# Attention in a four-stage kernel: value products next to ones products, row-maximum pieces placed anew

**Profile.** How to read it: one execution, slowest core, us unless ns; L and a number is a source line. 1 busy time by engine, 2 the same in 40 slices (tenths; PEclk the granted TensorE clock), 3 DMA queues, 4 the chain that set the end, 5 groups by cost and what they waited for, 6 DMA issues and landing times. The chain is left out here.

```text
span 5040.3 us, 67426 instructions
## 1 busy us (share of the span) xinstructions
PE 4162.1 (83%) x19927; PEld 2531.8 (50%) x19927; DVE 3217.7 (64%) x5593; ACT 2247.2 (45%) x5080; POOL 1993.4 (40%) x968
## 2 busy tenths in 40 slices
PE   7999989989779997999955888888888888795661
PEld 3444434434367775566533555555555555583220
DVE  2554544535342223477787999999999999485114
ACT  1332323323232222345444777777777777431120
POOL 4331323312012221022235776776777677440320
PEclk8999999999889998999987999999999999897885
DMA  3211221121210012222215133132231311465997
GB/s 109 62 46 46 68 84 43 51 59 51 72 64 30 20 34 93 71 100 96 89 71 148 45 96 87 43 96 79 53 94 46 87 46 35 148 224 166 303 298 237
DMA packets 198529, 465.42 MB, mean 92 GB/s; under 512 B 21760, under 2 KB 23424, under 8 KB 197696
## 3 DMA queue, kind: packets, MB, share of 16 engines
q1 hardware_dynamic: 175728, 392.99, 24.8%
q0 software_dynamic: 18256, 60.19, 4.2%
q10 hardware_dynamic: 4224, 8.39, 0.4%
HBM read 282.95 MB, written 127.94 MB: 82 GB/s over the span
## 5 line engine op out<-in xcount | busy, mean ns | idle before, releaser
L1403 POOL TENSOR_TENSOR sc_hb<-sc_b_all,sc_w 128x2048 f32<-128x2048 f32 x256 | 1158.6, 4526 | 460.8 <-PE sc_turn L1485 390.6
L1435 ACT ACTIVATE sc_decay<-sc_dt,sc_a_neg 128x512 f32<-128x512 f32 x1024 | 713.6, 697 | 403.8 <-DVE sc_hs L1545 384.6
L1476 PE MATMUL sc_y_acc<-sc_hb,sc_ident 128*128 128x512 f32 x1024 | 577.2, 646 | 246.5 <-DVE sc_hb L1521 242.9
L1421 ACT ACTIVATE sc_h_T<-sc_turn,sc_c_col 128x128 f32<-128x128 f32 x2048 | 574.0, 361 | 9.4 <-PE sc_turn L1485 9.4
L1463 PE MATMUL sc_y_acc<-sc_ident,sc_h_T 128*128 128x128 f32 x4096 | 540.6, 275 | 0.0
L518 DVE CUSTOM_DVE_ANT_0 at_masked<-at_misc,at_mask 128x128 bf16<-128x128 f32 (+3 forms) x512 | 244.0, 490 | 410.7 <-PE at_misc L397 405.8
L1463 PEld LDWEIGHTS sc_y_acc<-sc_ident,sc_h_T 128*128 128x128 f32 x4096 | 497.9, 192 | 0.0
L342 ACT ACTIVATE at_probs<-at_sc_T 128x512 f32<-128x512 f32 (+3 forms) x768 | 319.6, 503 | 272.8 <-PE at_sc_T L428 218.3
L1485 PEld LDWEIGHTS sc_turn<-sc_ident,sc_hb 128*128 128x128 f32 x2048 | 238.9, 142 | 359.3 <-issue 188.7
L1521 DVE TENSOR_TENSOR sc_hb<-sc_hs,sc_c_all 128x512 f32<-128x512 f32 x512 | 390.0, 762 | 0.0
L1545 DVE TENSOR_TENSOR_SCAN sc_hs<-sc_decay,sc_state,sc_hb 128x512 f32<-128x512 f32 x256 | 362.5, 1416 | 0.0
(11 more groups left out here) (263 smaller groups left out, 7736.9 us busy)
## 6 DMA issues: line engine op xcount, KB each, us to landing
ex_w<-in_w SPq DMA_DIRECT2D x32, 1536.0 KB, 10.9
sc_b_all<-bc_d SPq DMA_DIRECT2D x32, 1024.0 KB, 15.7
ex_w<-in_w SPq DMA_DIRECT2D x32, 768.0 KB, 15.9
at_q_st<-at_high SPq DMA_DIRECT2D x128, 128.0 KB, 3.5
sz_d<-fr_sz SPq DMA_DIRECT2D x64, 256.0 KB, 2.0
xs_d<-fr_xs SPq DMA_DIRECT2D x64, 256.0 KB, 2.0
dt_d<-fr_soft SPq DMA_DIRECT2D x64, 256.0 KB, 2.1
sc_dt<-dt_d SPq DMA_DIRECT2D x64, 256.0 KB, 3.3
```

What stands on the lines that cost most here:

```text
L1403: pool.tensor_tensor(hb[:, j], b_all[:, i // KC, j * QUAD:(j + 1) * QUAD], w[:, i % 2].unsqueeze(1).broadcast_to([P, QUAD, CHUNK]), ALU.mu ...
L1421: last = act.activation(h_T[:, o % KEPT, k], turn_b[o % 2][:, k], ACT.Copy, scale=c_col[:, i // KC, k, o:o + 1])
L1435: act.activation(decay[n % 2][:], dt[:, i % SLOTS], ACT.Exp, scale=a_neg[:, i % KC, n:n + 1]).then_inc(decay_done, 1)
L1476: pe.matmul(y_acc[i % 2][:], ident[:], hb[:, 2 * o // QUAD, 2 * o % QUAD], start=False, stop=False)
```

**Starting point.**

| | us |
|---|---|
| median of 3 runs (lowest, highest) | 5036.79 (5034.31, 5042.68) |
| the profiled execution | 5041.89 |
| its span in the profile | 5040.3 |
| TensorE busy, 100 to 1300 us | 188.82 + 185.03 + 187.93 + 187.66 + 184.24 + 182.21 = 1115.89 |
| VectorE busy, 100 to 1300 us | 108.68 + 91.68 + 112.62 + 92.26 + 91.29 + 105.82 = 602.35 |

**Reference program.**

```python
scores = jnp.einsum('bhqd,bhkd->bhqk', q, k) / math.sqrt(dh)
scores = jnp.where(causal, scores, jnp.finfo(jnp.float32).min)
probs = jax.nn.softmax(scores, axis=-1)
attn = jnp.einsum('bhqk,bhkd->bhqd', probs, v)
attn = attn.transpose(0, 2, 1, 3).reshape(B, S, D)
return jnp.einsum('bsi,oi->bso', attn, Wo)
```

**Modification.** The products with values and with ones are issued one behind the other. The pieces of a round, before in four quarters (after the scores of heads 0 and 1, after those of heads 2 and 3, between the two products, and behind them), are now counted in eighths: one after each head's scores, the fifth also after head 3's scores, and the last three eighths behind both products. In a round of eight pieces that is 1, 1, 1, 2, products, 3, where it was 2, 2, product, 2, product, 2.

```diff
                     todo = pieces_of(i, s) if more else []
 
-                    def some(quarter):
-                        for n, v in todo[quarter * len(todo) // 4:(quarter + 1) * len(todo) // 4]:
+                    def some(eighth, last=None):
+                        for n, v in todo[eighth * len(todo) // 8:(last or eighth + 1) * len(todo) // 8]:
                             piece(b, g + 1, n, u + v)
 
-                    for q, heads in enumerate((range(HG // 2), range(HG // 2, HG))):
+                    for h in range(HG):
                         if s + 1 < len(steps):
-                            scores(s + 1, heads)
-                        some(q)
+                            scores(s + 1, [h])
+                        some(h)
+                    some(HG)
                     if s == 0:
 
                         pe.wait_ge(block_done, b * BLOCKS + i + 1)
                     pe.wait_ge(exp_done, (b * TURN_ROUNDS + round_of(i, s) + 1) * HG + HG)
                     values(s, o_acc, lambda kt, h: v_all[:, kt, (g * HG + h) * DH:(g * HG + h + 1) * DH])
-                    some(2)
                     values(s, l_acc, lambda kt, h: ones[:]).then_inc(pv_done, 1)
-                    some(3)
+                    some(HG + 1, 8)
```

**Effect.** New time over old: 1.0151, so slower.

| | before | after |
|---|---|---|
| median, us | 5035.55 (4 runs) | 5111.28 (4 runs) |
| lowest to highest, us | 5032.82 to 5042.68 | 5102.60 to 5124.78 |
| profiled span, us | 5040.3 | 5113.7 |

The ratio is 1.0151, 95% interval 1.0125 to 1.0177: the kernel is slower by 76 us.

A forecast was written before the change was run, and what follows sets the result against it. Both TensorE and VectorE were taken as close to their limit in attention. Rounds of eight +27 us, of seven +5 us, of four or five -7 us summed to about +25 us: 5060 us, range 5030 to 5088.

The forecast's parts named there:

- VectorE runs dry behind the products; a round of eight goes from 5.70 to 6.1 or 6.2 us: Attention: two pieces, 1.1 us of VectorE work, cover 2.0 us of products; +0.45 us in 60 rounds of eight, 27 us.
- +5 us for rounds of seven, and -7 us for rounds of four and five: Attention's smaller rounds: about +0.3 us in 15 rounds of seven, and -0.25 us in 30 rounds of four or five.
- Leaving out one switch gives back 0.25 us a round, 26 us at most: One of two piece-product switches per round goes; the ones weights' issue wait, about 0.25 us, returns in 105 rounds.
- TensorE's clock was left out of the sum: The attention sum had no term for a change of TensorE's clock.
- 0.58 us once a round: Behind the products, VectorE idles 0.58 us more, from the first piece's start until its reduction starts.

The follow-up runs named there:

- the three orders of pieces that were run: Adjacent products with the full maximum and three pieces behind them (the changed kernel, 5111.28 us), four behind (5106.81 us) or two behind (5101.62 us).

**Why the prediction was wrong.**

The direction was right: slower. The forecast was 5060 us with a range of 5030 to 5088 us, and the kernel took 5111.28 us. Two steps failed: the terms for the rounds with fewer than eight pieces, which came out 29 us too low, and TensorE's clock, which stood in the sum at nothing and cost about 26 us.

The main cause of the slowdown is that the products with values and those with ones stand next to each other. Put together alone, with the pieces that stood between them moved behind them and the others left as before, they cost 66 us of the 76 (5106.81 against 5040.36 us). With the pieces spread between the scores, but the products apart, the kernel took 5041.50 us, which is no change. TensorE has only two banks for the pieces, and each must be read by VectorE before it is used again. Apart, each product covered the turn-round of a pair of pieces. Together, they cover one pair in 1.85 us, and two more pieces must be turned round between the scores. No run gave the pieces a third bank, so the part of the two banks is read off the waits and not tested by itself.

- *VectorE runs dry behind the products; a round of eight goes from 5.70 to 6.1 or 6.2 us.* The mechanism was right. VectorE stood idle for 1.83 us before the first maximum behind the products, and TensorE waited 85.1 us before the pieces for maxima, against 28.9 us before. From one start of the value products to the next, for the four intervals that end at the products of a round of eight pieces, the shortest grew by 0.30, 0.13, 0.50 and 0.90 us, 27 us in 15 turns, which is the forecast term. In part that is luck, for they grew unevenly and not by 0.45 us each: the round for which the sum was made took 6.70 us, because four of its six maxima are 512 keys wide, and the six took 3.94 us (1005.89 to 1009.83 in the trace, 0.34 us of it idle) and not the 3.3 us of the mean.
- *+5 us for rounds of seven, and -7 us for rounds of four and five.* This is the first step that failed, by size and by sign: -2 us together were forecast, and +27 us came. The interval that ends at the products of the round of seven grew by 0.99 us, 15 us in all; the one that ends at those of the round of five and the one behind the round of seven grew by 0.65 and 0.15 us, 12 us in all. The one that ends at the products of the round of four stayed at 1.42 us. The wait of the query projection for the banks, 6.3 us in 14 cases, had not been thought of.
- *Leaving out one switch gives back 0.25 us a round, 26 us at most.* The idle time before the loads of the ones weights, 40.5 us in 167 waits, was taken for the price of the switch. It rose to 73.0 us when the switch was gone, for now these loads wait while the value products still stream, twice 0.30 us in a round. From start to start the two products took 0.99 and 1.00 us apart and 1.85 us together, a gain of 0.14 us a round, which makes an estimate of 15 us in 105 rounds. The Trainium skill, "TensorEngine Tiling (Array Packing)", Key Properties, says that a change of tiling mode drains TensorE. The trace agrees that leaving out such a change saves something, and puts it at that 0.14 us.
- *TensorE's clock was left out of the sum.* This is the second step that failed. The time at 1.2 GHz between the first and the last products rose from 64.9 to 129.7 us, and rounds longer than the shortest of their kind account for 26 us of the 80 by which attention's rounds grew. Without the clock the time would have been about 5085 us, without the 29 us missed in the rounds with fewer than eight pieces about 5082 us: with only one of the two misses it would have stayed within the range. With adjacent products and the full maximum, the three orders of pieces that were run had 116.1, 129.7 and 139.9 us at the lower clock. With the maximum cut to about half its time, by taking it over a part of the keys, the new order had 61.4 us, about as much as the kernel before. So adjacency brought the lower clock only together with VectorE's full work. The Trainium skill, "TensorE: Matmul & The Clock Gate", Part 1, says that activity releases the throttle and that its lack brings it back; the trace agrees in direction, for TensorE stood idle before the pieces' matmuls for 90.1 us in the changed kernel, 34.5 us before, and 36.8 us in the new order with the light maximum. Which wait brings the clock down in a given round was not isolated.
- *Apart from 0.58 us once a round, VectorE's work was taken for the whole price.* With the light maximum, 0.27 us a piece instead of 0.55, the new order was still slower than the old by 34 us (4999.24 against 4965.22 us), and TensorE's idle time before the pieces rose from 7.9 to 36.8 us. A part of the turn-round is no work of VectorE: a maximum starts 0.57 us after its piece's matmul and a bank is free after 0.93 us even then.

By the shortest rounds, the 80 us of the rounds split into 35 us that stay with the light maximum (2.36 us a turn), 19 us more with VectorE's full work (3.62 - 2.36 = 1.26 us a turn), and 26 us in rounds that go with the lower clock. This split is worked out from separate profiles. For the last part, 27 of the 28 us by which the changed kernel's rounds exceed the shortest of their kind lie in intervals touched by the lower clock; what made the clock fall there is not shown.

**What to carry to other kernels.**

Between two engines that share two buffers, count how many buffer turn-rounds each block of other work covers: here two blocks of 1 us covered two, one block of 2 us covered one. Take the turn-round from start to start in the trace, hand-over included, and not as the consumer's busy time. A weight load's "issue" wait was no estimate here of what leaving a switch out gives back: it rose from 40.5 to 73.0 us. Where TensorE's waits grow, ask whether a term for its clock belongs in the sum; here it was about 26 us of 76.

**What the runs showed of the hardware.**

- Even a piece of 128 to 256 keys had its maximum start only 0.5 to 0.6 us after its matmul's start (893.88 to 894.40 and 1012.99 to 1013.57 in the traces), and with a maximum of 0.29 us its bank took the next piece after 0.93 us (913.84 to 914.77).
- The time at the lower clock (1.2 GHz) between the first and the last products doubled, from 64.9 to 129.7 us, and the increase lies in the rounds with pieces (13.6 to 71.4 us), where TensorE's idle time before the pieces' matmuls rose from 34.5 to 90.1 us. With the products adjacent and the light maximum, at 36.8 us of such idle time, it was 61.4 us.
- Eight products of 32 columns, 512 wide, took 0.88 us from start to start ahead of eight more of their kind, and 0.97 to 1.00 us ahead of matmuls in another form.
